# Experts' scales on GpSimd with a power, totals inside the Gram products, the leaving root moved ahead

**Profiler page.** How to read it: one execution, slowest core, us unless ns; L and a number is a source line. 1 busy time by engine, 2 the same in 40 slices (tenths; PEclk the granted TensorE clock), 3 DMA queues, 4 the chain that set the end, 5 groups by cost and what they waited for, 6 DMA issues and landing times.

```text
span 689.7 us, 17012 instructions
## 1 busy us (share of the span) xinstructions
PE 594.0 (86%) x5031; PEld 514.7 (75%) x5031; DVE 447.7 (65%) x1226; ACT 441.3 (64%) x875; POOL 322.4 (47%) x435
## 2 busy tenths in 40 slices
PE   4778988988887799999999999999999999999300
PEld 3557776776765588889898878989899898888200
DVE  5469999999987664544576443444444445678884
ACT  1647577677755584757567875757566575778643
POOL 4000234533626713477763422435354476764685
PEclk9889999999998999999999999999999999999855
DMA  7635554562255342112113221221221169562538
GB/s 252 208 127 209 184 163 146 185 214 83 74 164 205 93 117 86 40 56 80 48 48 110 86 71 33 79 78 55 74 60 43 53 126 211 120 98 63 118 117 163
DMA packets 45273, 78.26 MB, mean 113 GB/s; under 512 B 16962, under 2 KB 30596, under 8 KB 44804
## 3 DMA queue, kind: packets, MB, share of 16 engines
q1 hardware_dynamic: 33492, 48.19, 21.6%
q0 software_dynamic: 11696, 28.98, 17.6%
HBM read 48.17 MB, written 28.98 MB: 112 GB/s over the span
## 4 chain that ended last, share of the span: by engine, by line
PE 54%; DVE 23%; issue 7%; ACT 6%; POOL 5%; DMA 4%; ACTq 0%; DVEq 0%; POOLq 0%; SPq 0%
PE banks L525 16%; PE banks L527 15%; PE banks L526 15%; DVE st L1572 3%; DVE W L1718 2%; PE banks L1082 2%; DVE W L1722 2%; DMA X<-y_rows 2%; ACT X L1485 2%; PE banks L1014 1%; ACT W L1348 1%; DVE zone L1661 1%; PE banks L949 1%; DVE zone L1666 1%; POOL pay L861 1%
## 5 line engine op out<-in xcount | busy, mean ns | idle before, releaser
L1485 ACT ACTIVATE X<-banks,b1T,tab 128x256 f32<-128x256 f32 (+1 forms) x320 | 152.8, 532 | 114.1 <-PE banks L527 92.3
L1951 DVE SCALAR_TENSOR_TENSOR stage<-X,tab,stage 128x512 f16<-128x512 f32 (+1 forms) x160 | 109.5, 698 | 126.4 <-ACT stage L1491 121.1
L525 PE MATMUL banks<-X,W 128*128 128x256 f16 (+1 forms) x640 | 167.6, 265 | 5.6 <-DVE X L1958 4.5
L527 PE MATMUL banks<-X,W 128*128 128x256 f16 (+1 forms) x640 | 167.5, 264 | 0.0
L526 PE MATMUL banks<-X,W 128*128 128x256 f16 (+1 forms) x640 | 166.6, 263 | 0.0
L525 PE MATMUL banks<-W,stage 128*128 x576 | 157.1, 273 | 4.7 <-DVE stage L1951 3.3
L813 POOL DMA_INDIRECT y_rows<-X,tb x72 | 81.6, 1133 | 165.8 <-DVE X L1975 149.4
L526 PE MATMUL banks<-W,stage 128*128 x576 | 157.1, 273 | 0.0
L527 PE MATMUL banks<-W,stage 128*128 x576 | 157.0, 273 | 0.0
L1491 ACT ACTIVATE stage<-X,tab 128x512 f16<-128x512 f32 (+1 forms) x160 | 106.9, 677 | 10.4 <-ACT X L1485 6.6
L802 POOL DMA_INDIRECT X<-xf_rows,tb x72 | 84.3, 1171 | 32.4 <-issue 21.3
(11 more groups left out here) (294 smaller groups left out, 1018.1 us busy)
## 6 DMA issues: line engine op xcount, KB each, us to landing
stage<-in_L_ffn_W SPq DMA_DIRECT2D x10, 1024.0 KB, 8.4
W<-in_L_ffn_W SPq DMA_DIRECT2D x6, 1024.0 KB, 7.5
X<-in_L_attn_x SPq DMA_DIRECT2D x8, 512.0 KB, 5.4
out<-X SPq DMA_DIRECT2D x8, 512.0 KB, 4.0
xf_rows<-zone SPq DMA_DIRECT2D x8, 512.0 KB, 4.0
u_rows<-b2b SPq DMA_DIRECT2D x8, 512.0 KB
X<-y_rows POOLq DMA_DIRECT2D x8, 512.0 KB, 9.8
away<-W SPq DMA_DIRECT2D x1, 2048.0 KB, 7.5
```

Of the source, the lines that this page charges most:

```text
L525: pe.matmul(o, lh, rh, start=first, stop=False)
L527: return pe.matmul(o, ll, rh, start=False, stop=last)
L1485: a.activation(h32[:, m % 2, r * BT:(r + 1) * BT][:, span(j, p)], PS[m][:, r * BT:(r + 1) * BT][:, span(j, p)], ACT.Gelu, bias=b1T[:, bass ...
L1951: v.scalar_tensor_tensor(o[1], src, tab[:, 1, bass.ds(e, 1)], o[0], ALU.mult, ALU.subtract).then_inc(h_low, 1)
```

**Timings so far.**

| | before |
|---|---|
| time, median of 3 | 691.24 us |
| profiled execution | 691.49 us, span 689.7 us |
| TensorE busy | 594.0 us (86%) |
| VectorE busy | 447.7 us (65%) |
| ScalarE busy | 441.3 us (64%) |
| GpSimd busy | 322.4 us (47%) |
| VectorE busy in 100 to 140 us | 38.10 of 40 us |
| TensorE busy in 100 to 140 us | 34.78 of 40 us |
| wait of TensorE ahead of the totals (L1056) in one step | 0.71 us |
| nine VectorE instructions of an expert's scales (L1699 to L1713) in one step | start 108.03 to 108.66 us and 110.38 to 111.15 us |

**Reference program.**

```python
x = x + _layernorm(attn(_layernorm(x)))            # x: 8 x 512 x 256
# attn: Q = l2norm(x @ Wq.T + bq), K = l2norm(x @ Wk.T + bk), V = x @ Wv.T + bv
#   x + gamma * (value_sum + Q (K V)) / (L + Q . (sum K + EPS))
# ffn, on the layer-normed x:
probs = softmax(flat @ gate_W); topk_w, topk_idx = top_k(probs, 2)
out = 0.5 * gelu(flat @ shared_W + shared_b)
for e in range(8):
    h = gelu(flat @ W1[e] + b1[e])                 # W1[e]: 256 x 1024
    out = out + combine[:, e:e + 1] * (h @ W2[e] + b2[e])   # W2[e]: 1024 x 256
x = x + _layernorm(_layernorm_affine(out))
```

**Patch.** GpSimd makes the experts' scales with a power instead of a reciprocal and a root (column 3 of `eps`, already used for powers, holds the exponent), and it cuts them to powers of two in integer arithmetic. The first two experts' come before its loop, those of the others between placing and the writing of the table, the last ahead of the first gathers. TensorE sums the totals between the first and the second half of the Gram products. ScalarE takes the root for the leaving block (`spread(2, ...)`) right behind the norms, ahead of `totals_out`. ScalarE and VectorE wait for the last expert's table entries before the experts' blocks.

```diff
--- before.py
+++ after.py
@@ -22,8 +22,9 @@
 NORMS, TAILOR = 3, 3
 SETUP_V = 14
 LOW_ROW = 32
-EV_BOUNDS, EV = 4, 9
+EV_MASKED, EV = 7, 11
 EXP_MASK = 0x7F800000
+EXP_ONE = float(0x00800000)
 EXP_FLIP = float(0x7F000000)
 BT = 256
 HALVES = BT // P
@@ -124,6 +125,7 @@
         ebnd = sb("ebnd", [P, 4], F32)
         escl = sb("escl", [P, 4], F32)
         einv = sb("einv", [P, 4], F32)
+        eexp = sb("eexp", [P, 4], I32)
         tab = sb("tab", [P, 3, E], F32)
         slot_i = sb("slot_i", [P, B, 2, T], I32)[:, :, :, :]
         pay = sb("pay", [P, B, T, 2, 4], I32)[:, :, :, :, :]
@@ -377,7 +379,6 @@
         gap_ready = sem("gap_ready")
         share_ready = sem("share_ready")
         expert_steps = sem("expert_steps")
-        expert_roots = sem("expert_roots")
         setup_roots = sem("setup_roots")
         shared_high = sem("shared_high")
         enter_dev = sem("enter_dev")
@@ -783,6 +784,27 @@
                 g.wait_ge(placed, PLACES * (b + 1))
                 g.tensor_copy(place_then[:, b - FIRST + 1, :], place_of).then_inc(first_placed, 1)
 
+            def expert_tables(i):
+                e = TURN[i]
+                g.wait_ge(totals_ready, i + 1)
+                g.wait_ge(w1_low, i)
+                g.wait_ge(w2_low, i)
+                settle(g)
+                link = chain(g, expert_steps, EV * i)
+                link(g.tensor_scalar(ebnd[:, 2:3], etot[:, 0:1], float(D), None, ALU.mult))
+                link(g.tensor_tensor(ebnd[:, 2:3], ebnd[:, 2:3], etot[:, 2:3], ALU.add))
+                link(g.tensor_scalar(ebnd[:, 0:2], etot[:, 0:2], 1e-24, 1.0 / TOP / TOP, ALU.max, ALU.mult))
+                link(g.tensor_scalar(ebnd[:, 2:3], ebnd[:, 2:3], 2.0 / TOP / TOP, 1e-24 / TOP / TOP, ALU.mult, ALU.max))
+                link(g.tensor_tensor(escl[:, 0:3], ebnd[:, 0:3], eps[:, 3:4].broadcast_to([P, 3]), ALU.pow))
+                link(g.tensor_scalar(eexp[:, 0:3], escl[:, 0:3].bitcast(I32), 1.0 / EXP_ONE, -0.5, ALU.mult, ALU.add))
+                link(g.tensor_scalar(escl[:, 0:3].bitcast(I32), eexp[:, 0:3], EXP_ONE, None, ALU.mult))
+                assert link.count[0] == EV_MASKED
+                link(g.tensor_scalar(einv[:, 0:3].bitcast(I32), escl[:, 0:3].bitcast(I32), -1.0, EXP_FLIP, ALU.mult, ALU.add))
+                link(g.tensor_scalar(tab[:, 0, e:e + 1], einv[:, 0:1], 1.0 / SX, None, ALU.mult))
+                link(g.tensor_copy(tab[:, 1, e:e + 1], escl[:, 2:3]))
+                link(g.tensor_tensor(tab[:, 2, e:e + 1], einv[:, 1:2], einv[:, 2:3], ALU.mult))
+                assert link.count[0] == EV
+
             def write_slots(b, t):
                 for k in range(2):
                     g.indirect_dma_start(out=table, out_offset=bass.IndirectOffsetOnAxis(ap=slot_i[:, b, k, t:t + 1], axis=0),
@@ -813,10 +835,13 @@
                     g.indirect_dma_start(out=y_rows, out_offset=bass.IndirectOffsetOnAxis(ap=tb[:, j % ROWS, h, 1:2], axis=0),
                                          in_=y32[:, j % 2 * HALVES + h, :], in_offset=None).then_inc(y_stored[j % 2], 16)
 
+            expert_tables(0)
+            expert_tables(1)
             g.wait_ge(table_init, 16)
             for b in range(B - 2):
                 if b + 3 == B:
                     g.wait_ge(cosines_ps, B)
+                    expert_tables(E - 1)
                     gather(0)
                     gather(1)
                 place(b)
@@ -824,6 +849,8 @@
                     keep_places(b)
                 g.wait_ge(placed, PLACES * (b + 1))
                 settle(g)
+                if b + 3 < B:
+                    expert_tables(b + 2)
                 write_slots(b, 0)
                 g.wait_ge(mix_ps, b + 3)
                 write_slots(b, 1)
@@ -939,15 +966,16 @@
             mm.then_inc(wqk_turned, 1)
             pe.wait_ge(consts_set, 6)
 
-            def grams(b):
+            def grams(b, lo=0, hi=NF):
                 pe.wait_ge(xs_ready, T * (b + 1))
                 pe.wait_ge(gram_ready, b)
                 pe.wait_ge(u_ready, past(T * (b - 2)))
                 pe.wait_ge(counts_ready, past(b - 2))
-                for i in range(NF):
+                for i in range(lo, hi):
                     for t in range(T):
                         mm = pe.matmul(GRAM_PS[:, i * D:(i + 1) * D], xs[:, t, i * P:(i + 1) * P], xs[:, t, :], start=(t == 0), stop=(t == T - 1))
-                mm.then_inc(gram_ps, 1)
+                if hi == NF:
+                    mm.then_inc(gram_ps, 1)
 
             def turn_x(b, f):
                 pe.wait_ge(xs_ready, T * (b + 1))
@@ -1092,10 +1120,12 @@
                 if mixing is not None:
                     key_norms(mixing)
                     cosines(mixing)
+                if entering is not None:
+                    grams(entering, 0, 1)
                 if i is not None:
                     totals(i)
                 if entering is not None:
-                    grams(entering)
+                    grams(entering, 1, NF)
                 if mixing is not None:
                     mix(mixing)
                 if leaving is not None:
@@ -1348,21 +1378,14 @@
                 a.activation(w1_part(slot(i), 0), staged(i, 0), ACT.Square, accum_out=essq[:, 0:1]).then_inc(w1_squares, 1)
                 a.activation(bsq[:, :], b1T[:, TURN[i] * NH:(TURN[i] + 1) * NH], ACT.Square, accum_out=essq[:, 2:3]).then_inc(w1_squares, 1)
 
-            def expert_scales(i):
-                a.wait_ge(expert_steps, EV * i + EV_BOUNDS)
-                a.wait_ge(w1_low, i)
-                a.wait_ge(w2_low, i)
-                settle(a)
-                a.activation(escl[:, 0:3], ebnd[:, 0:3], ACT.Sqrt, scale=TOP * TOP).then_inc(expert_roots, 1)
-
             def w1_highs(i):
-                a.wait_ge(expert_steps, EV * i + EV_BOUNDS + 1)
+                a.wait_ge(expert_steps, EV * i + EV_MASKED)
                 a.wait_ge(w1_squares, 2 * (i + 1))
                 settle(a)
                 a.activation(w1_part(slot(i), 0), staged(i, 0), ACT.Copy, scale=escl[:, 0:1]).then_inc(w1_high, 1)
 
             def w2_highs(i):
-                a.wait_ge(expert_steps, EV * i + EV_BOUNDS + 1)
+                a.wait_ge(expert_steps, EV * i + EV_MASKED)
                 a.wait_ge(w2_squares, i + 1)
                 settle(a)
                 a.activation(w2_part(slot(i), 0), staged(i, 1), ACT.Copy, scale=escl[:, 1:2]).then_inc(w2_high, 1)
@@ -1387,14 +1410,12 @@
                     w1_square(i)
                 if mixing is not None:
                     q_roots(mixing)
+                if leaving is not None:
+                    spread(2, x1_dev, (x1_mean, T * (leaving + 1)), 0, 1.0 / SX / SX)
                 if i is not None:
                     totals_out(i)
-                if leaving is not None:
-                    spread(2, x1_dev, (x1_mean, T * (leaving + 1)), 0, 1.0 / SX / SX)
                 if mixing is not None:
                     cosines_out(mixing)
-                if i is not None:
-                    expert_scales(i)
                 if leaving is not None:
                     xf_high(leaving)
                 if entering is not None:
@@ -1459,7 +1480,6 @@
                 spread(2, x1_dev, (x1_mean, T * b), 0, 1.0 / SX / SX)
                 cosines_out(b)
                 totals_out(E - 1)
-                expert_scales(E - 1)
                 xf_high(b - 1)
                 mix_scale(b)
                 w1_highs(E - 1)
@@ -1521,6 +1541,7 @@
             spread(2, x1_dev, (x1_mean, T * B), 0, 1.0 / SX / SX)
             a.preload_act_table(ACT.Gelu)
             a.wait_ge(blocks_ready, 1)
+            a.wait_ge(expert_steps, EV * E)
             gelu(0, 0, 2)
             xf_high(B - 1)
             gelu(0, 2, 4)
@@ -1692,27 +1713,6 @@
                 v.tensor_tensor(both, pick[b % 2][0], pick[b % 2][1], ALU.add).then_inc(both_ready, 1)
                 v.tensor_tensor(gap[b % 2], best[1], best[0], ALU.subtract).then_inc(gap_ready, 1)
 
-            def expert_bounds(i):
-                link = chain(v, expert_steps, EV * i)
-                v.wait_ge(totals_ready, i + 1)
-                v.wait_ge(expert_roots, i)
-                link(v.scalar_tensor_tensor(ebnd[:, 2:3], etot[:, 0:1], float(D), etot[:, 2:3], ALU.mult, ALU.add))
-                link(v.tensor_scalar(ebnd[:, 0:2], etot[:, 0:2], 1e-24, None, ALU.max))
-                link(v.tensor_scalar(ebnd[:, 2:3], ebnd[:, 2:3], 2.0, 1e-24, ALU.mult, ALU.max))
-                link(v.reciprocal(ebnd[:, 0:3], ebnd[:, 0:3]))
-                assert link.count[0] == EV_BOUNDS
-
-            def expert_tables(i):
-                e = TURN[i]
-                link = chain(v, expert_steps, EV * i + EV_BOUNDS)
-                v.wait_ge(expert_roots, i + 1)
-                link(v.tensor_scalar(escl[:, 0:3].bitcast(I32), escl[:, 0:3].bitcast(I32), EXP_MASK, None, ALU.bitwise_and))
-                link(v.tensor_scalar(einv[:, 0:3].bitcast(I32), escl[:, 0:3].bitcast(I32), -1.0, EXP_FLIP, ALU.mult, ALU.add))
```

(12 more changed lines are left out.)

**After the run.** Run time went up by 2.1%.

The changed kernel takes 706.38 us, the median of 8 runs (704.95 to 707.32), against 691.44 us before in the same series (8 runs, 689.47 to 693.18). The ratio is 1.0214, with a 95% interval of 1.0196 to 1.0232: the change costs 14.9 us, clear of the noise and close to 2%.

What follows compares the result with a forecast made beforehand. The prediction took the repeating step of about 24.5 us, with VectorE almost never idle, to bound the kernel. Six steps at +0.4 us, the first at -0.6 us and the last at 0 gave +1.8 us: 693.0 us, range 689.0 to 696.5 us.

Steps and rivals of the forecast that it cites:

- the low half of W1 has only 0.4 us of slack: In the repeating step, VectorE's low half of W1 ended at 117.28 us, ScalarE's high half it needs at 116.88 us.
- VectorE's freed time turns into waiting: Nine small VectorE instructions go, about 1.8 us a step, but VectorE then waits, as its low half of W1 starts later.
- the masked scales come at 112.8 us: GpSimd after placing ends at 109.26 us: 2.7 us of instructions give 112.3 us, meeting VectorE's L1666 makes it 112.8 us.
- the low half of W1 starts 0.1 to 0.6 us later: ScalarE needs 4.84 us without a gap from L1368 to the end of L1362, so VectorE's L1718 starts that much later.
- priced at 0.9 us: GpSimd's power in the scales' chain: about 0.9 us, from 0.72 us for two columns and 1.27 us for four.
- an instruction of GpSimd would meet L1687: A GpSimd instruction meeting this VectorE one (L1666 before) took 0.82 instead of 0.25 us; expected inside the chain of scales.
- TensorE no longer waits 0.71 us for the totals: On TensorE in each step: mix products end some 0.6 us earlier; if nothing else bound, each step shrinks by about that.
- six steps at +0.4 us: Six repeating steps each lengthen by 0.4 us through the later low half of W1, +2.4 us together.
- the first step gains 0.6 us: In the first step VectorE waits for TensorE, so the earlier mix products shorten it by 0.6 us.
- nothing in the last: The last step is bound by the mix products and the later gathers have slack enough, so it changes by 0.
- their slack held nearly as forecast: The gathers that move 3.5 us back were said to have more slack than that, costing 0.
- The strongest other way: Power and neighbours under 2 us, masked scales before ScalarE is free at about 111.5 us; faster by over 0.5%: 0.14.

**Why the prediction was wrong.**

The forecast was 693.0 us with a range up to 696.5 us; the kernel takes 706.4 us against 691.4 us before, 2.1% slower. The point of the forecast lay on the right side (1.8 us slower), but the loss is 14.9 us, 8 times as much, and one of its two parts wasn't in the forecast at all.

**Main cause.** While the blocks pass attention the kernel repeats a step; in the five steps in which GpSimd places tokens, 26.9 to 27.9 us instead of 24.6 us long, two losses follow on each other, about 1.4 us each in the one looked at. (A step is counted here from one 512-column VectorE product on the entering block, which comes once per step, in this one at 102.94 us before and at 105.75 us after.) The expert's scales reach ScalarE late, so VectorE's low halves of the weights are late by 1.43 us. And the same wait keeps TensorE idle for 3.40 us ahead of the shared projection; its granted clock falls from 1.00 to 0.50, the 264-column products take 0.42 instead of 0.28 us, and VectorE waits another 1.17 us for the turned mixing matrix, which it needs next. With TensorE kept busy in that idle time by seven useless products, the clock stayed at 1.00, the steps took 26.0 us and the kernel 701.9 us: ratio 1.0150 instead of 1.0214, though the scales came as late as ever. With the scales on GpSimd but totals and root in their old places, one step kept its clock at 1.00 by itself in spite of 3.11 us without work, and it took 25.99 us too. So the lower clock is a cause and cost some 4.4 us of the 14.9 us in the medians. The greater part of the rest is the lateness of the scales: a step at full clock is longer by 1.44 us, as much as the low half of W1 is late.

**That the low half of W1 has only 0.4 us of slack, and that VectorE's freed time turns into waiting.** Right. VectorE waits 1.56 us for the high half of W2 and 0.45 us for that of W1, where it waited for neither.

**That the masked scales come at 112.8 us, so that the low half of W1 starts 0.1 to 0.6 us later.** The mechanism was right, the size was off: it started 1.43 us later. The masked scales were ready 10.8 us into the step (116.55 - 105.75) and not 9.9 us as forecast (112.8 - 102.94). Three terms were too small, and of the lateness at the low half the last is the largest. Placing ended 0.3 us later, as its last two instructions took 0.97 instead of 0.64 us beside VectorE's leaving rows, which the change itself had moved earlier. The handover from placing to the first instruction took 0.41 us. And the power took 1.86 us: it had been priced at 0.9 us, and 0.89 us is what it takes in the last step with VectorE quiet, but it started 0.12 us behind VectorE's subtraction of the halves (L1687, before the change L1666, 1.23 us) and was held up for 0.97 us. That an instruction of GpSimd would meet L1687 was foreseen, at 0.5 us. With a subtraction in place of the power the held-up instruction was 1.17 us long, and the kernel took 700.6 us; scales and idle time both shrank in it, so it prices neither alone.

**That TensorE no longer waits 0.71 us for the totals, so that the mix products end 0.6 us earlier.** True (they end 9.03 us into the step instead of 10.00 us) and no gain. The forecast took it as time won and never asked what TensorE does next. It comes earlier to a wait whose end is set by others, and the short idle times become one long one. With the old scales kept and only the totals and the leaving root moved, the kernel already took 702.8 us (ratio 1.0166): 2.03 us of idle time ahead of the turns (transposes) of the leaving rows, the clock fallen behind it. Four useless products in that place brought it to 696.3 us (1.0070). The 5 us that stay belong to that kernel and not to the changed one: with its bounds still ahead of the leaving rows, VectorE got the totals later and waited 0.98 us instead of 0.21 us.

The new place of the totals also makes them later for whoever waits for them: ScalarE copies them out 5.61 us into the step instead of 4.83 us. In the second step nothing is placed, so GpSimd waits for them, and that step was 2.5 us longer. With the scales on GpSimd but the totals and the root in their old places it took 24.5 us, as before the change, and the kernel 700.0 us (ratio 1.0119) instead of 706.4 us. The forecast had the moved totals as a gain only.

**The step that failed outright.** The sum followed one path, GpSimd to ScalarE to VectorE, and left TensorE out. ScalarE runs in order: its copy of the turned leaving rows stands behind the high half of W2, so TensorE inherited the wait for GpSimd, 3.40 us of it, and then the clock. The forecast had nothing for that term. It is 1.4 us of the step looked at, and most of the 2.5 us that the second step lost, where ScalarE's high halves were only about 0.9 us late.

**The sum: six steps at +0.4 us, the first step gains 0.6 us, nothing in the last: +1.8 us.** The first step gained 1.3 us in the profiled execution, though that step varied from 24.7 to 26.3 us among the kernels run. The others lost 2.5 us once and 2.9 us in the mean of the five that place tokens; the forecast had +0.4 us for all six. Up to the first scatter behind the last step (55.2 us from the last of those VectorE products before, 55.6 us after) the later gathers cost some 0.4 us, so their slack held nearly as forecast. The profiled execution of the changed kernel took 3.0 us more in all behind the steps; what the rest of that is stays open, and runs of the kernel before spread over 4 us themselves.

The strongest other way, each step 0.5 us shorter and 688.0 us, needed scales in under 2 us behind placing; they took 4.15 us (112.40 to 116.55). Where they were in time and the clock held, the gain was real: the second step of the kernel with the subtraction took 23.8 us, 0.7 us less than before.

**What to carry to other kernels.**

Work taken off the busiest engine pays only if its new home delivers by the old deadline, counted in the order of every engine that waits behind it; list all of those, TensorE too, not just the nearest. When TensorE comes earlier to a wait it can't shorten, ask how its idle times now add up and what clock it will have behind them: idle times of 0.3 to 1.2 us, several in a step, left the clock alone here, and one piece of 2.0 to 3.7 us brought the lower clock on top in all of the repeating steps but two. A filler of useless products is a quick way to find out whether a lower clock is a cause or only a symptom.

**What the runs showed of the hardware.**

The granted clock fell behind single idle times of TensorE of 2.03, 2.39, 2.69 and 3.40 us in otherwise busy steps, and stayed at 1.00 in the second to seventh step of before, with idle times of 1.16 us at most. It fell to 0.50, the lower of the two levels, and useless products in the gap kept it up. The length of the idle time alone doesn't decide it: with the scales on GpSimd and the rest as before, the clock stayed at 1.00 behind 3.11 us in one step and fell behind 3.10 us in the next, and with ScalarE's copy for the projection moved ahead it stayed at 1.00 behind 2.46 us once. The Trainium skill, "TensorE: Matmul & The Clock Gate", section on HAM oscillation, tells of a matmul kernel in which the wait between two bursts drops the clock, again for every burst; by that, the traces agree, but for those two steps.

A GpSimd instruction of three columns that started 0.1 us behind VectorE's L1687 did not get slower by a share but ended only after it: one instruction of the changed kernel's third step, in the timeline of GpSimd and VectorE:

```profile
86.22 1.22 POOL L797 TENSOR_SCALAR ebnd<-ebnd 128x1 f32<-128x1 f32 x1
87.52 0.89 POOL L798 TENSOR_TENSOR escl<-ebnd,eps 128x3 f32<-128x3 f32 x1
...
86.12 1.22 DVE L1687 TENSOR_TENSOR zone<-zone 128x1024 f16<-128x1024 f32 x1 [0.89 <-ACT zone L1335]
```

There it was the instruction ahead of the power, 0.25 us long elsewhere, that took 1.22 us, and the power had its 0.89 us: whichever instruction meets L1687 pays, and the chain pays about 1 us once. The Trainium skill, "SBUF — State Buffer", section on the two separate sides, calls the port pair that VectorE and GpSimd share an exclusive lock held for a whole instruction, also where VectorE's has two SBUF inputs and GpSimd's reads SBUF; L1687 has two, and by that, the trace agrees.

The writing of the experts' table is held up as well in the changed kernel, in the step from 105.75 us on:

```profile
119.37 2.56 POOL L810 DMA_INDIRECT table<-pay,slot_i  x1 [0.30 <-issue]
122.23 2.47 POOL L810 DMA_INDIRECT table<-pay,slot_i  x1 [0.30 <-issue]
125.01 0.96 POOL L810 DMA_INDIRECT table<-pay,slot_i  x1 [0.30 <-issue]
```

The two that began while a low half ran on VectorE (118.72 to 121.07 and 121.52 to 123.87 us) took 2.56 and 2.47 us instead of 0.96 us, and each ended 0.8 to 0.9 us behind it. GpSimd then waits 3.99 us for TensorE, so in this step the trace shows no cost of it.

No run here took the meeting with L1687 out of every step, so what it costs in the whole time wasn't measured. One step shows its size. With the scales on GpSimd and the rest as before, the power started 0.03 us ahead of VectorE's instruction in the last step that places tokens; it took 0.89 us, VectorE's 1.25 us, so neither was held up, which doesn't agree with an exclusive lock. The low half of W1 started 14.86 us into the step instead of 15.78 us: 0.9 us earlier, about as much as the power was shorter.
